# Eigenvector merges on one Trainium2 core: another root update in two kinds, chunk-wise level ends, and the diffusion layer in Horner form

**Profiler page.** How to read it: one execution, slowest core, us unless ns; L and a number is a source line. 1 busy time by engine, 2 the same in 40 slices (tenths; PEclk the granted TensorE clock), 3 DMA queues, 4 the chain that set the end, 5 groups by cost and what they waited for, 6 DMA issues and landing times. The chain is left out here.

```text
span 4369.5 us, 81639 instructions
## 1 busy us (share of the span) xinstructions
PE 2968.4 (68%) x21390; PEld 2151.6 (49%) x21390; DVE 3368.4 (77%) x19528; ACT 930.0 (21%) x3812; POOL 1213.4 (28%) x5213
## 2 busy tenths in 40 slices
PE   4787877777766665655346754668888864759694
PEld 3666666666655454444224432334444444647572
DVE  6888888888888888888687888889699738961553
ACT  1221222222233333333111110111111102321201
POOL 2545455555555555555200110000000000000000
PEclk6555555555555555555568877888999967879777
DMA  1000000000000000000110000000000000000001
GB/s 59 2 2 2 2 2 2 2 2 2 2 1 2 1 2 1 1 1 1 44 39 1 1 0 0 0 0 1 0 1 0 1 0 1 0 0 0 0 1 39
DMA packets 22431, 24.06 MB, mean 6 GB/s; under 512 B 2192, under 2 KB 20624, under 8 KB 21520
## 3 DMA queue, kind: packets, MB, share of 16 engines
q1 hardware_dynamic: 22032, 19.47, 1.4%
HBM read 15.28 MB, written 4.19 MB: 4 GB/s over the span
## 5 line engine op out<-in xcount | busy, mean ns | idle before, releaser
L302 PE MATMUL h_sums<-h_P,ones 128*128 128x60 f32 (+3 forms) x1020 | 315.3, 404 | 244.5 <-DVE h_P L488 165.9
L725 PE MATMUL d_acc<-d_h,U 128*128 128x512 f32 x1024 | 474.2, 607 | 0.0
L310 PE MATMUL h_axp<-h_XV,ident 128*128 128x64 f32 x1018 | 337.4, 435 | 182.9 <-POOL h_XV L354 182.9
L283 PE MATMUL h_sums<-h_parts,ones 128*128 128x19 f32 (+2 forms) x1020 | 315.3, 399 | 186.9 <-DVE h_parts L441 165.2
L787 POOL TENSOR_TENSOR m_c_mid<-m_c_m,m_halves 128x4 f32<-128x4 f32 x90 | 90.6, 1007 | 1217.6 <-DVE m_c_m L976 1217.6
L302 PEld LDWEIGHTS h_sums<-h_P,ones 128*128 128x128 f32 x1020 | 254.9, 310 | 305.2 <-issue 305.2
L291 PE MATMUL h_axp<-h_XV,x 128*128 128x4 bf16 x11514 | 388.5, 169 | 16.8 <-DVE h_CX L452 15.5
L283 PEld LDWEIGHTS h_sums<-h_parts,ones 128*128 128x128 f32 x1020 | 256.5, 312 | 272.7 <-DVE h_parts L441 232.9
L310 PEld LDWEIGHTS h_axp<-h_XV,ident 128*128 128x128 f32 x1018 | 254.7, 311 | 265.8 <-DVE h_y L526 216.8
L340 POOL TENSOR_TENSOR h_root<-urow,h_halves 128x1 f32<-128x1 f32 x510 | 277.1, 543 | 382.7 <-DVE urow L493 382.7
L291 PEld LDWEIGHTS h_axp<-h_XV,x 128*128 128x128 bf16 x11514 | 362.4, 105 | 34.0 <-DVE h_CX L452 24.9
(11 more groups left out here) (499 smaller groups left out, 7389.1 us busy)
## 6 DMA issues: line engine op xcount, KB each, us to landing
cut<-in_c_cut SPq DMA_DIRECT2D x1, 4608.0 KB, 13.7
x<-in_x SPq DMA_DIRECT2D x16, 256.0 KB, 5.3
out<-x SPq DMA_DIRECT2D x16, 256.0 KB, 3.7
adj<-in_adj SPq DMA_DIRECT2D x1, 1024.0 KB, 5.2
below<-in_c_below SPq DMA_DIRECT2D x1, 1024.0 KB, 7.6
neps<-in_c_neps SPq DMA_DIRECT2D x1, 1024.0 KB, 8.9
UT<-in_c_ramp SPq DMA_DIRECT2D x1, 1024.0 KB, 10.7
same<-in_c_same SPq DMA_DIRECT2D x1, 448.0 KB, 10.3
```

The lines of the kernel that those rows point to most:

```text
L283: nc.tensor.matmul(PS1[:, lo:hi], m.ones[:], parts[:, lo:hi], start=True, stop=True).then_inc(sums_ready, 1)
L302: nc.tensor.matmul(PS2[:, :, T1 * c0:], m.ones[:], P2[:, :, c0:, :].rearrange("p i c t -> p i (c t)"), start=True, stop=True).then_inc(pv_ ...
L310: nc.tensor.matmul(sides(PSE), m.ident[:, r:r + 1].broadcast_to([P, P]), sides(XV[:, cr, 0:2 * RIGHT]), start=True, stop=True).then_inc(ro ...
L725: nc.tensor.matmul(self.acc[:], m.mixT[:, c, r * P:(r + 1) * P], src[:, :, c, :], start=(c == 0), stop=False, skip_group_check=True)
```

**Timings so far.**

- median of 3 runs: 4371.05 us
- lowest, highest: 4370.43, 4371.77 us
- profiled execution, its time: 4372.59 us
- its span in the trace: 4369.5 us
- mean granted TensorE clock: 0.667 of full
- busy: PE, DVE, ACT, POOL: 2968.4, 3368.4, 930.0, 1213.4 us

**Computes.**

```
# layer 0: diffusion, 8 Euler steps
h = einsum('bnd,ed->bne', x, fc_in_w) + fc_in_b
w_eff = w * clip(d, 0, 1) @ w.T ; dt = 1/8
for _ in range(8):
    ax = einsum('nm,bmd->bnd', adj_mx, h)
    f = sigmoid(alpha_train)[:, None] * 0.5 * (ax - h) + h @ w_eff - h + x0
    h = h + dt * f
# layer 2: spectral filter
L_norm = d_inv_sqrt[:, None] * (diag(deg) - A) * d_inv_sqrt[None, :]
_, U = eigh(L_norm)
agg = einsum('mn,bnd->bmd', U.T, features) ; out = relu(agg @ W1 + b1) @ W2 + b2
return einsum('nm,bmd->bnd', U, out)
```

**Modification.**

- **Root updates.** The loop is gone; the updates stand one behind the other. `UPDATES` gives their kinds for each level: two of kind 0 (cubic: three sums over each row and a root that POOL takes by pow, for which DVE waits), then 1, 2, 2, 3, 4, 5, 6, 6 and 6 of kind 2 (quadratic: two sums). Kind 1 is not used. The sums take a start value or a factor from memory (`sg`, `x`) where they had constants. The first guess is new and takes a root on POOL as well.
- **Broadcast operations.** To size 128 (`flat`) many operations that went chunk by chunk become one over all four.
- **Level ends.** `sT_ready`, `sT_copied` and `product_ready` are counted by chunk, not by level.
- **Horner diffusion.** The 8 steps are written as a sum of M^k x G_k, evaluated as h = M h + x G_k from k = 8 down. The nine 128x128 matrices G_k (and their bias rows gT) are made in `build_laplacian` by `grow` on PE with ACT's copies, before any sample is there; the rows M^k 1 that the bias needs (`ones_k`) by a chain of matrix-vector products in `read_tridiagonal`. 160 units (g, k, r): k = 9 is four transposes of x, k = 8 four matmuls of 128 columns, the others these and four of 512. Each has one eviction, into a double buffer. By `COST` and `BUDGET` the levels get 11, 6, 6, 7, 9, 19, 17, 33 and 52 units, of which 3, 6, 6, 7, 9, 11, 17, 25 and 44 are of k below 8.
- **Reading.** `cut` and x are loaded within `read_tridiagonal`. The 36 values `rho` come from 31 matmuls; POOL builds `mixT`. `prepare_diffusion` is gone.

The core of the diff:

```diff
+            def grow(t):
+                pe.wait_ge(poly_taken, t + 2)
+                now, last = poly[:, t % 2], (new if t < T_STEPS - 1 else new_last)
+                for q in range((t + 1) // 3 + 1):
+                    lo, hi = 3 * q, min(t + 1, 3 * q + 2)
+                    a = max(1, lo)
+                    span = lambda i, j: pp[:, q, (i - lo) * FB:(j - lo + 1) * FB].rearrange("p (k f) -> p k f", f=FB)
+                    i = nc.tensor.matmul(span(a, hi), m.ident[:], now[:, a - 1:hi, :], start=True, stop=False, skip_group_check=True)
+                    if q == 0:
+                        nc.tensor.matmul(pp[:, 0, 0:FB], m.ident[:], last[:], start=False, stop=False, skip_group_check=True)
+                    if lo <= t:
+                        b = min(t, hi)
+                        i = nc.tensor.matmul(span(lo, b), W[:], now[:, lo:b + 1, :], start=False, stop=True, skip_group_check=True)
+                i.then_inc(poly_ready, 1)
...
+            for t in range(2, T_STEPS):
+                grow(t)
...
-ROOT_STEPS = 10
+CUBIC_ROOT, CUBIC, QUADRATIC = range(3)
+UPDATES = {2: (0, 0, 2), 4: (0, 0, 2, 2), 8: (0, 0, 2, 2), 16: (0, 0, 2, 2, 2), 32: (0, 0, 2, 2, 2, 2),
+           64: (0, 0, 2, 2, 2, 2, 2), 128: (0, 0, 2, 2, 2, 2, 2, 2), 256: (0, 0, 2, 2, 2, 2, 2, 2), 512: (0, 0, 2, 2, 2, 2, 2, 2)}
...
+            pe.wait_ge(diag_ready, 3)
+            for l, size in enumerate(LEVELS):
+                if size <= P:
+                    t = nc.tensor.matmul(rhop[:, l, :], m.same[:, l, :], vals[:, l, :], start=True, stop=True)
+                else:
+                    w = size // P
+                    for c in range(C):
+                        g = c // w * w
+                        for j in range(g, g + w):
+                            t = nc.tensor.matmul(rhop[:, l, c:c + 1], m.ones[:], vals[:, l, j:j + 1], start=(j == g),
+                                                 stop=(j == g + w - 1))
+            t.then_inc(rows_ready, 1)
...
+            for k in range(T_STEPS):
+                if k:
+                    pe.wait_ge(u_ready, k)
+                for r in range(C):
+                    for c in range(C):
+                        t = nc.tensor.matmul(ups[:, r:r + 1], m.mixT[:, c, r * P:(r + 1) * P], u[:, c, k:k + 1],
+                                             start=(c == 0), stop=(c == C - 1))
+                t.then_inc(ups_ready, 1)
...
+            for k in range(T_STEPS):
+                act.wait_ge(ups_ready, k + 1)
+                nc.scalar.activation(u[:, :, k + 1], ups[:], ACT.Copy).then_inc(u_ready, 1)
...
-    SHARE = (2, 2, 2, 2, 2, 2, 4, 8, 12)
+    COST = {T_STEPS + 1: 0.7, T_STEPS: 1.1}
+    BUDGET = (28, 34, 36, 42, 50, 66, 92, 140, 10000)
...
+        for n in self.share[level]:
+            g, k, r = self.units[n]
+            acc, src = self.acc[:, n % 2], self.h[:, (k + 1) % 2]
+            if n == 0:
+                pe.wait_ge(m.x_loaded, 16 * B)
+            if n > 1:
+                pe.wait_ge(self.taken, n - 1)
+            if k > T_STEPS:
                 for j in range(GROUP):
...
+                    i = nc.tensor.transpose(acc[:, j, :], m.x[:, GROUP * g + j, r, :], m.ident[:])
+            else:
+                if k == T_STEPS and r == 0:
+                    pe.wait_ge(self.taken, n)
                 for j in range(GROUP):
...
+                    i = nc.tensor.matmul(acc[:, j, :], self.xT[:, r, j, :], m.G[:, k, :], start=(j == 0),
+                                         stop=(k == T_STEPS), skip_group_check=True)
+                if k == 0:
+                    nc.tensor.matmul(acc, m.ones_k[0:T_STEPS + 1, r * P:(r + 1) * P],
+                                     m.gT[0:T_STEPS + 1, :].unsqueeze(1).broadcast_to([T_STEPS + 1, GROUP, F]), start=False,
+                                     stop=False, skip_group_check=True)
+                if k < T_STEPS:
+                    for c in range(C):
+                        if r == 0 and c == C - 1:
+                            pe.wait_ge(self.taken, n)
+                        i = nc.tensor.matmul(acc, m.mixT[:, c, r * P:(r + 1) * P], src[:, :, c, :], start=False,
+                                             stop=(c == C - 1), skip_group_check=True)
+            i.then_inc(self.ready, 1)
...
+                def minus_x(x):
+                    if W < P:
+                        return v.tensor_tensor(part(work), part(dist), wide(K(x)), ALU.subtract)
+                    for c in range(C):
+                        t = v.tensor_scalar(work[:, c, 0:W], dist[:, c, 0:W], col[x][:, c:c + 1], None, ALU.subtract)
+                    return t
...
+                for kind in UPDATES[size]:
+                    do(minus_x("x"))
+                    gx_done = do.send(v.tensor_tensor(K("gx"), K("G"), K("x"), ALU.subtract))
+                    do(v.reciprocal(part(work), part(work)))
+                    for c in range(C):
+                        t = v.tensor_tensor_reduce(scr[:, c, 0:W], work[:, c, 0:W], z2[:, c, 0:W], 1.0, k("sg", c), ALU.mult, ALU.add,
+                                                   k("F", c))
+                    F_done = do.send(t)
+                    wx_done = do.send(v.reciprocal(K("wx"), K("gx")))
+                    do.reach(F_done)
+                    for c in range(C):
+                        t = v.tensor_tensor_reduce(pen[:, c, 0:W], scr[:, c, 0:W], work[:, c, 0:W], k("x", c), 0.0, ALU.mult, ALU.add,
+                                                   k("a1", c))
+                    a1_done = do.send(t)
+                    do.reach(wx_done)
+                    wx_done = do.send(v.tensor_tensor(K("wx"), K("wx"), K("x"), ALU.mult))
+                    up_done = do.send(v.tensor_scalar(K("up"), K("F"), 0.0, None, ALU.is_lt))
+                    v.scalar_tensor_tensor(K("F2"), K("F"), -2.0 if kind == CUBIC_ROOT else -1.0, K("x"), ALU.mult, ALU.mult)
+                    do.reach(a1_done)
+                    if kind != QUADRATIC:
+                        for c in range(C):
+                            t = v.tensor_tensor_reduce(scr[:, c, 0:W], pen[:, c, 0:W], work[:, c, 0:W], k("x", c), 0.0, ALU.mult,
+                                                       ALU.add, k("a2", c))
+                        a2_done = do.send(t)
...
+                    if kind == CUBIC_ROOT:
+                        v.tensor_scalar(K("F4"), K("F"), -4.0, None, ALU.mult)
+                        do(v.tensor_tensor(K("t2"), K("b"), K("b"), ALU.mult))
+                        do(v.tensor_tensor(K("a2"), K("a2"), K("t3"), ALU.add))
+                        do(v.tensor_tensor(K("a2"), K("a2"), K("F4"), ALU.mult))
+                        do(v.tensor_tensor(K("a2"), K("a2"), K("t2"), ALU.add))
+                        v.tensor_scalar(K("disc"), K("a2"), 0.0, None, ALU.max).then_inc(root_in, 1)
+                        roots += 1
+                        dve.wait_ge(root_out, roots)
+                        do(v.tensor_tensor(K("b"), K("b"), K("root"), ALU.add))
...
-                dve.wait_ge(sT_ready, l + 1)
-                for c in range(C):
-                    t = v.tensor_copy(sk[:, c, 0:V], ps[:, c, 0:V])
-                t.then_inc(sT_copied, 1)
-                dve.wait_ge(product_ready, l + 1)
-                for c in range(C):
+                for c in range(C):
+                    dve.wait_ge(sT_ready, l * C + c + 1)
+                    v.tensor_copy(sk[:, c, 0:V], ps[:, c, 0:V]).then_inc(sT_copied, 1)
+                for c in range(C):
+                    dve.wait_ge(product_ready, l * C + (c // (V // P) + 1) * (V // P))
                     t = v.tensor_copy(m.vecT[:, c, vat[c]:vat[c] + V], ps[:, c, 0:V])
```

More of the change, by code:

```diff
@@ L679, in _ @@
+            dve.wait_ge(rows_ready, 3)
+            do(v.tensor_copy(m.rho[:], rhop[:]))
+            dve.wait_ge(cut_loaded, 16)
+            for l in range(len(LEVELS)):
+                t = v.tensor_tensor(m.urow[:, l, :], m.cut[:, l, 1, :], sgn[:], ALU.mult)
             do(t)
[L680 to L681 removed]
+            for l in range(len(LEVELS)):
+                t = v.tensor_tensor(m.urow[:, l, :], m.urow[:, l, :], m.cut[:, l, 0, :], ALU.add)
@@ L698, in __init__ @@
         sb = lambda n, *s: ctx.enter_context(nc.sbuf_tensor("d_" + n, [P, *s], F32))
-        self.h, self.hT = sb("h", 2, GROUP, C, F), sb("hT", GROUP, P)
-        self.tp = ctx.enter_context(nc.psum_tensor("d_turn", [P, GROUP, P], F32))
-        self.acc = ctx.enter_context(nc.psum_tensor("d_acc", [P, GROUP, F], F32))
-    def passes(self, level):
-        first = sum(self.SHARE[:level])
-        for p in range(first, first + self.SHARE[level]):
-            yield p, p // (T_STEPS + 1), p % (T_STEPS + 1)
+        self.h, self.xT = sb("h", 2, GROUP, C, F), sb("xT", C, GROUP, P)
@@ new lines, in __init__ @@
+        self.acc = ctx.enter_context(nc.psum_tensor("d_acc", [P, 2, GROUP, F], F32))
+        self.units = [(g, k, r) for g in range(B // GROUP) for k in range(T_STEPS + 1, -1, -1) for r in range(C)]
```

(38 more changed lines are left out.)

563 lines of the change are left out of this document (309 added, 254 removed).

**After the run.** New time over old: 0.949, so faster.

The changed kernel takes 4146.72 us, the median of four runs (4144.17 to 4153.18); the kernel before, measured beside it, 4370.74 us. The ratio is 0.949 with a 95% interval of 0.9473 to 0.9506: 224 us less. The forecast was 4165 us.

The account below looks back on a forecast made before the run. DVE's own work and loop was taken to bound eight merge levels, with diffusion entering at one. 4372.59 - 182 - 16 - 45 + 26 + 11 = 4166, median 1.5 lower: 4165 us, likeliest range 4140 to 4195.

Parts of the forecast that it names:

- Root updates: In the merges, 18 cubic and 35 quadratic updates replace 90 iterations: 621.5 us against 803.55, -182.
- The rival of free scalars: In the root updates' sums, scalars from memory cost nothing, 30 us less: 4135; chance 0.08.
- Ahead of and behind the updates: In the merges: fewer operations ahead, -16; behind, the 19.1 us stall gone and 26 saved by broadcast and chunk-wise ends, -45.
- Diffusion: On PE beside the merges: full units of 4.32 us stay hidden by 12 us or more and cost nothing.
- The fourth rival, half clock: Diffusion in the merges runs at half clock, the norm comes late, some 270 us in all: 4435; chance 0.04.
- Laplacian: Coefficient growth on PE makes the stage 43 us at full clock, 59.5 at half; taken as 48, +26.
- the first rival: PE's clock rises in the chain u and the growth, 28 and 5 us less: 4132; chance 0.13.
- Reading: The stage from tridiagonalization to first merge, its end set by PE's chain: 82.7 us against 72.19, with 0.5 around +11.
- POOL's eight operations for mixT too: In the reading, these hide beside the rho matmuls; POOL may be twice as slow before it shows.
- The chain u: In the reading, eight steps of 32 one-column records, 6.8 us each plus a 0.46 hand-off: 58; 30 at full clock.
- the clock rival: PE works nearly without a break in the chain u, so its clock rises there, 28 us less; chance 0.13 with growth.
- Code supply: Some 4,200 straight-line DVE instructions in place of a loop are supplied more slowly, 160 us lost: 4325; chance 0.03.

Follow-up runs that it names:

- Experiment 1: The kernel before with the new `merge_levels` and `UPDATES`, but the old Laplacian, reading and diffusion: 4235.11 us, 0.9688.
- experiment 3: The changed kernel with POOL beginning `mixT` only once DVE has the off-diagonal values: 4146.02 us, 0.9485; reading stage 82.6 us against 87.1.
- Experiment 5: The changed kernel with the chain u moved from the reading to between diffusion units of the first four levels: 4100.38 us, 0.9381.
- experiment 9: The kernel before with its ten iterations written out one behind the other, on DVE and POOL: 4342.74 us, 0.9935.
- experiment 8: The changed kernel with the chain u in the merges, POOL later, boundary rows before the rho wait, growth step 2 earlier: 4086.17 us, 0.9353.
- experiment 11: The changed kernel run again with nothing altered, five rounds: 4150.95 us, 0.9493.
- experiment 2: The changed kernel with the old `merge_levels` and its loop of ten: 4395.35 us, 1.0058.

**Why the prediction was right, and where it was off.**

The mechanism was right in each step but one, and one cover was thinner than forecast; 4165 was 18 us too high. By its own terms, for the profiled run:

- **Root updates**, -182: measured -190. A quadratic update takes 4.95 us at size 2 and 23.5 at 512, a cubic one 7.85 and 28.5: 0.1 and 0.25 less than priced, times 35 and 18, so 8 us. The scalar in a sum costs what was taken for it: 750 ns where 688 stood, in DVE's groups at size 512, the first row before, the second after:

```profile
L841 DVE CUSTOM_DVE_ANT_0 m_scr<-m_work,m_z 128x512 f32<-128x512 f32 x40 | 25.3, 688 | 0.3
```

```profile
L1113 DVE CUSTOM_DVE_ANT_0 m_pen<-m_scr,m_work,m_c_x 128x512 f32<-128x512 f32 x32 | 22.2, 750 | 0.0
```

  The rival of free scalars falls with these rows. Of the 190, some 32 are the loop's way back; the rest is what 53 updates, the cubic ones dearer, save against 90 iterations.
- **Ahead of and behind the updates**, -16 and -45: measured -19 and -49.
- **Diffusion** hidden: right; it ended 9.8 us ahead at the least, where 12 was forecast. But the 12 was size 4's (10.3 measured); for size 2 the prediction's own numbers leave 19 (45 - 8 - 18), and 9.8 came. Two terms were short there. PE starts its 16 narrow matmuls 7.5 us into the level, so the diffusion starts at 10.9, not 8. And its 18 us took 23.4, because the units of k = 9 and 8 ran mostly at the lower clock. Windows over these light units and over the three full ones behind them:

```profile
2261.34:2272.60 11.26, 10.48 (x57) 9.74 (x58) 9.42 (x110) 4.78 (x8) 1.01 (x1) 0.60 0.01 3
2272.60:2284.71 12.11, 12.11 (x42) 6.17 (x40) 10.13 (x105) 1.20 (x2) 2.28 (x3) 1.00 0.00 1
```

  Experiment 1 shows what this cover is worth. The fourth rival, half clock, falls as a price, since the norm is never waited for in the changed kernel (mean clock 0.81 over the merges); in these light units it was there in part.
- **Laplacian**, +26: measured +22.8, and less in other runs with the same Laplacian (a stage of 42.3 to 43.2, against 44.9). Its 48 was a choice half way between two clocks, not a reading; the clock did rise on the way, and early. Two rows of PE's timeline, the same operation in growth steps 3 and 4:

```profile
49.51 1.50 PE L129 MATMUL lap_pp<-lap_poly,lap_W 128*128 128x387 f32 x2
...
53.69 0.81 PE L129 MATMUL lap_pp<-lap_poly,lap_W 128*128 128x387 f32 x2
```

  This half of the first rival, worth 5 us, came mostly true.
- **Reading**, +11: measured +14.9. This is the mis-sized term, and the step that failed is "POOL's eight operations for mixT too" are hidden. Their own time is; but while they run they hold up DVE, and that stands ahead of the rho matmuls (4.5 us, experiment 3). The chain u itself went as priced:

```profile
2190.34 6.96 PE L703 MATMUL t_ups<-t_u,U 128*128 128x1 f32 x32
2197.58 6.99 PE L703 MATMUL t_ups<-t_u,U 128*128 128x1 f32 x32 [0.27 <-ACT t_u L718]
```

  Eight steps of 7.25 us are 58 at a clock of 0.50, though PE stands still for only 0.27 in each. So the clock rival falls for the chain. The Trainium skill (TensorE: Matmul & The Clock Gate, "Why this matters for your kernels") would have it at the upper clock there, and the trace disagrees for these one-column matmuls. Experiment 5 shows a step that begins at 1.00 right behind wide matmuls.
- **Code supply**: experiment 9 speaks against that rival.
- **What is left**: updates, ahead, behind and Laplacian came 8, 3, 4 and 3 us below their forecast, the reading 4 above, and the other stages add 1 (1.3 + 1.8 - 2.1). From 4166 that gives the profiled 4153; the median of the runs was 6.5 lower still, and no profile shows where in those runs. Between profiled runs, two stages move with the clock. One is outside the change: `apply_reflectors` took 120.45 us here and 114.70 in experiment 8, at granted clocks of 0.69 and 0.73. The other is the Laplacian, which makes the 2.2 us between this run and experiment 11's.

**What to carry to other kernels.**

Shortening an engine's work uncovers what ran beside it, so the cover is priced in the same step: here the new merges alone gave 137 us, and Horner, alone a loss, made it 224. Preparation that a rewrite moves ahead of a loop is paid in full unless it too is put beside other work: the chain u cost 58 us in the open, and once it stood between diffusion units the whole fell by 46. Work "hidden" on POOL must be checked against DVE's instructions beside it, not only against its own end.

**What the runs showed of the hardware.**

- A TENSOR_SCALAR over 512 columns on DVE took 1.23 to 1.48 us in place of 0.48, and a sum over 128 columns 1.23 to 1.33 in place of 0.29, beside a POOL instruction, each until just behind the end of that one. A RECIPROCAL on one column beside the first of them (at 2168.92) took 0.16, as in experiment 3. The Trainium skill (SBUF — State Buffer, "Who interferes with whom") says that the two engines share a pair of ports, that an instruction which needs the pair holds it for its whole length, and that the one that comes second waits; the trace agrees, to 0.14 to 0.28 us.
- A stream of one-column matmuls, busy for all but 0.27 us in 7.25, stayed at 0.50 for 58 us.
- The loop's way back took 0.39 us in the kernel before, and in experiment 2 some 0.52 and 0.48 in turn from one level to the next, for a loop of the same 60 instructions. What sets it is open.
